# A vision tower's first stage: order of low parts, roots, token copies and weight preparation

## The edit

The first stage is reordered; the arithmetic stays. GpSimd's `norms` does the low parts ahead of the roots. VectorE takes the statistics ahead of the token copy `tok_h`, between the two `x32_out` copies. The permuting, turning and multiplying of the attention weights moves ahead of the group loop, on VectorE and TensorE, and `tok_cols(0)` goes ahead of `tok_rows(2)`. The five remaining pieces are taken at iterations 0, 1, 4, 5 and 6.

```diff
-PREP_AT = (1, 2, 3, 4, 5, 6, 7)
+PREP_AT = (0, 1, 4, 5, 6)
 ...
             def norms(t):
+                for n in scales_at(t):
+                    low_part(n)
                 for n in norms_at(t):
                     roots_of(n)
-                for n in scales_at(t):
-                    low_part(n)
 
             for g in range(GROUPS):
                 norms(g - GROUPS)
-                if g == PREP_AT[4]:
+                if g == PREP_AT[2]:
                     pool.wait_ge(prep_dve, EPS_ADDED)
                     inverse_root(s12[:, :, :], s12[:, :, :]).then_inc(prep_pool, 1)
 ...  VectorE
+            prep_turned()
             ft_copy(0)
+            prep_products()
             for g in range(GROUPS):
                 if g + 1 < GROUPS:
                     ft_copy(g + 1)
                 for n in turns_at(g - GROUPS)[0:1]:
                     x32_out(n, bank[5])
+                for n in norms_at(g - GROUPS):
+                    statistics(n)
                 tok_h(g)
                 for n in turns_at(g - GROUPS)[1:2]:
                     x32_out(n, bank[5])
-                for n in norms_at(g - GROUPS):
-                    statistics(n)
                 if g in PREP_AT:
-                    (prep_turned, prep_products, prep_products_maxima, prep_products_split, prep_vectors, prep_factors,
-                     prep_small)[PREP_AT.index(g)]()
+                    (prep_products_maxima, prep_products_split, prep_vectors, prep_factors, prep_small)[PREP_AT.index(g)]()
 ...  TensorE
             tok_turn_rows(1)
+            prep_turn()
+            tok_cols(0)
             tok_rows(2)
-            tok_cols(0)
+            prep_products()
             for g in range(GROUPS):
 ...
                 if g == PREP_AT[0]:
-                    prep_turn()
+                    turn_maxima(0, 2, PRODUCTS_MAX)
                 elif g == PREP_AT[1]:
-                    prep_products()
+                    spread_maxima(2, MAXIMA_READY)
                 elif g == PREP_AT[2]:
-                    turn_maxima(0, 2, PRODUCTS_MAX)
-                elif g == PREP_AT[3]:
-                    spread_maxima(2, MAXIMA_READY)
+                    prep_vectors()
                 elif g == PREP_AT[4]:
-                    prep_vectors()
-                elif g == PREP_AT[6]:
                     prep_small()
```

## What the kernel has to compute

```python
h = _L0_tok_ref(x, tok_W, tok_b)      # 2-level Haar maps, resized to 8x8, 7 maps @ W + b
h = h + _L0_attn_ref(_layernorm(h), Wq, Wk, Wv, Wo)
#   attn = sigmoid(einsum('bifh,bjfh->bijh', q, k) * 8); relu((attn v) @ Wo)
h = h + _L0_ffn_ref(_layernorm(h), ...)   # layer norm, top 2 of 8, gelu experts
h = h + _L1_attn_ref(_layernorm(h), ...)  # softmax attention, batch norm, relu
h = h + _L1_ffn_ref(_layernorm(h), ...)   # 8 gated experts of three layers
```

## Baseline

| | |
|---|---|
| time, median of 3 | 644.93 us (644.89 to 646.15) |
| profiled execution | 645.54 us, span 643.7 us |
| busy share of the span | PE 84%, VectorE 60%, ScalarE 58%, GpSimd 45% |
| chain that ended last | PE 66%, GpSimd 9%, VectorE 9%, ScalarE 8% |
| granted TensorE clock, 35 to 110 us | 0.50 of full |

### Profiler output for the unedited kernel

The page is one execution under the profiler, slowest core; times in us unless marked ns, Lnnn a source line. Parts: engine busy times, 40 slices in busy tenths (PEclk is TensorE's granted clock), DMA queues, the critical chain, the costliest instruction groups (busy, mean ns, idle before and its releaser), DMA issues.

```text
span 643.7 us, 14467 instructions
## 1 busy us (share of the span) xinstructions
PE 544.0 (84%) x5359; PEld 306.4 (48%) x5359; DVE 384.7 (60%) x1100; ACT 370.2 (58%) x730; POOL 289.4 (45%) x500
## 2 busy tenths in 40 slices
PE   3697647698899999869998999967994878999996
PEld 1264335465677777424343334435872554333332
DVE  1244553645755677336978767755786863556555
ACT  2124343285688888858676677724774754454551
POOL 9342344123566565455666666645223871500000
PEclk9955555697999999898999999967895658999999
DMA  9961121000000004022343153200000000001101
GB/s 182 189 149 34 33 66 49 1 2 2 2 4 2 4 3 138 2 81 79 93 116 119 56 180 115 95 2 1 4 4 0 2 2 0 16 18 24 26 17 34
DMA packets 45718, 31.30 MB, mean 49 GB/s; under 512 B 34160, under 2 KB 35920, under 8 KB 45648
## 3 DMA queue, kind: packets, MB, share of 16 engines
q1 hardware_dynamic: 44592, 29.68, 18.3%
q0 software_dynamic: 1056, 0.68, 0.6%
HBM read 25.90 MB, written 4.46 MB: 47 GB/s over the span
## 4 chain that ended last, share of the span: by engine, by line
PE 66%; POOL 9%; DVE 9%; ACT 8%; issue 5%; DMA 2%; SPq 1%; DVEq 0%; POOLq 0%; ACTq 0%
PE bank L1581 59%; POOL rstd L653 4%; POOL xcat L694 2%; ACT arena L914 2%; PE bank L1699 2%; DMA stage<-in_x_dram 2%; ACT xn L829 2%; ACT x16all L793 1%; PE bank L1719 1%; PE bank L2096 1%; POOL late L725 1%; DVE xn L1230 1%; DVE late L1375 1%; SPq L579 1%; DVE xn L1490 1%
## 5 line engine op out<-in xcount | busy, mean ns | idle before, releaser
L1581 PE MATMUL bank<-x16all,whi 128*128 128x512 f16 (+1 forms) x320 | 112.4, 385 | 3.2 <-ACT arena L914 2.0
L1581 PE MATMUL bank<-x16all,wlo 128*128 128x512 f16 (+1 forms) x320 | 111.1, 380 | 0.0
L914 ACT ACTIVATE arena<-bank,b1c,wscale 128x512 f32<-128x512 f32 x128 | 90.5, 782 | 10.3 <-PE bank L1581 10.2
L725 POOL TENSOR_TENSOR late<-late 128x512 f32<-128x512 f32 x48 | 60.9, 1268 | 58.8 <-DVE late L1375 58.8
L793 ACT ACTIVATE x16all<-bank 128x512 f16<-128x512 f16 (+1 forms) x64 | 38.5, 601 | 84.4 <-PE bank L1699 47.2
L1581 PE MATMUL bank<-arena,w 128*64 128x512 f32 x256 | 65.0, 621 | 4.3 <-DVE late L1375 4.3
L653 POOL TENSOR_TENSOR rstd<-rstd,minus_half 128x4 f32<-128x4 f32 x64 | 66.0, 1032 | 5.0
L1256 DVE COPY arena<-bank 128x512 f32<-128x512 f32 x80 | 52.7, 687 | 23.4 <-PE bank L1581 23.1
L1375 DVE SCALAR_TENSOR_TENSOR late<-bank,cols,stage 128x512 f32<-128x512 f32 x64 | 46.2, 738 | 25.0 <-issue 14.0
L1581 PEld LDWEIGHTS bank<-x16all,whi 128*128 128x128 f16 (+1 forms) x320 | 29.6, 104 | 65.5 <-ACT arena L914 23.8
L694 POOL TENSOR_TENSOR xcat<-xn,xcat 128x256 f16<-128x256 f32 x64 | 43.2, 681 | 30.3 <-ACT xcat L793 30.1
(11 more groups left out here) (233 smaller groups left out, 1019.0 us busy)
## 6 DMA issues: line engine op xcount, KB each, us to landing
stage<-expert_weights SPq DMA_DIRECT2D x128, 128.0 KB, 3.0
stage<-in_x_dram SPq DMA_DIRECT2D x8, 576.0 KB, 7.6
tokens<-late SPq DMA_DIRECT2D x8, 256.0 KB, 2.2
h<-tokens SPq DMA_DIRECT2D x8, 256.0 KB, 3.0
out_dram<-h SPq DMA_DIRECT2D x16, 128.0 KB, 2.0
arena<-in_L_ffn_W_dram SPq DMA_DIRECT2D x2, 256.0 KB
x32all<-in_L_attn_Wo_dram SPq DMA_DIRECT2D x2, 128.0 KB, 6.1
w<-in_L_ffn_W_dram POOLq DMA_DIRECT2D x1, 256.0 KB, 8.7
```

Of the source, the lines that this page charges most:

```text
L725: nc.gpsimd.tensor_tensor(y[:, 0, :], y[:, 0, :], y[:, k, :], ALU.add).then_inc(tree_step, 1)
L914: nc.scalar.activation(gbuf[:, ck.u, e, :], bank_of(ck, "up", f"e{e}")[:, :], ACT.Gelu, bias=b1c[:, e:e + 1], scale=scale_of(wscale, "W1") ...
L1581: return mm(out, lhsT, rhs, start=start, stop=stop)
```

## Measured

The edit saved 3.4% of the run time.

The kernel after takes 621.85 us (median of 4, 621.17 to 621.98) against 644.91 us before (median of 4): a ratio of 0.9662 with a 95% interval of 0.9634 to 0.9690, with 23.1 us between the medians. (The ratio of the two medians themselves is 0.9642 and lies inside that interval.) The forecast was 622.

The account below looks back on a forecast made before the run. The prediction took the first 120 us to be bound by a ring of waits, not by an engine. Its terms, 6 + 1 + 8 + 8, made 23 us less: 622 us, between 613 and 631.

Parts of the forecast that it names:

- the small preparation: Group loop, moved from iteration 7 to 6: iteration 6 about 3.5 us longer, tail 19.5 to about 9.5; net 8 us less.
- The ring: Group loop: with low parts ahead of roots, an iteration falls from 12.4 to 10.3 us; three iterations save about 6 us.
- the earlier statistics: VectorE in the group loop: statistics ahead of the token copy also feed the roots earlier; no separate size given.
- The 1 us: Group loop, where VectorE's splitting of the weights used to sit: about 1 us more saved.
- The prologue: Ahead of the group loop: takes out a 4.4 us wait and the products, 12 us; gives back about 4, net 8 us.
- The attention loop: Attention chunks sharing the new order: roots end about 1 us before they are needed, so nothing lost.

## Looking back

### Why the prediction was right, point by point

**The main cause.** The change took 23.1 us (644.91 to 621.85) out of the first stage: the attention's start moved from 120.21 to 97.36 us, 22.9 us, and from there to the end the two traces differ by under 1 us. By the traces the 22.9 us are 7.7 in three iterations of the group loop (12.4 to 13.6 us each before, 10.3 after), 8.4 from the move of the small preparation (its new iteration 1.3 us longer, the time behind the loop 9.8 shorter) and 6.7 from an earlier first turn, the first turn of a pair of norms in the loop.

Three parts were each undone alone, and the two orders weigh most. With both of them (low parts ahead of roots, statistics ahead of the token copy) put back the kernel took 633.85 us, 12.0 more; with the small preparation back at the last iteration 629.02 us, 7.2 more; with the attention weights' preparation back in the loop, at iterations 0 to 3, 628.77 us, 6.9 more. These sum to 26.1, 3 us more than the change, because the parts do not stand by themselves. Early statistics shorten the time behind the loop by 1.8 us only where the small preparation is gone from it, so these 1.8 us are counted twice. At the first turn the three undone kernels lose 10.4 us together, where the change won 6.7. In the loop it is the other way: where the small preparation fills TensorE's wait, the iteration takes 13.74 us with either order, so the orders' 2 us of that iteration show in none of the three.

**The ring: right in size, wrong in what it was put down to.** The prediction said that an iteration of the group loop is a ring of waits (turns, scaling, high parts, low parts, turns) that the roots lengthen, and that it would fall from 12.4 to 10.3 us. It fell to 10.28 to 10.29. But it named the low parts' place as the cause and the earlier statistics as an extra. Either one does it: with the roots first again and the statistics early the ring was 10.29 us and the time 622.09 us, because the roots end at 62.54, before the high parts; with the statistics late and the low parts first it was 10.3 us as well. Only with both put back was it 12.4 to 12.6. The step missed was to ask when the roots would end if their input came earlier. The 1 us that the prediction added where VectorE's splitting of the weights used to sit is borne out: that iteration took 13.61 us before, and GpSimd's small instructions beside the splitting took up to 1.10 us in place of 0.20.

**The prologue: near its size in the sum, but not by its mechanism.** The prologue is the attention weights' preparation, moved ahead of the group loop. The prediction took 12 us out of the loop, a 4.4 us wait and the products' 7.3, and gave 4 back: 8 us. The first turn came 6.7 us earlier (50.09 to 43.40). But the products did not go: they cost 7.4 us of TensorE in their new place too, still ahead of the first turn. From the same point near 13 us to the first turn, TensorE's idle time fell by 3.2 us (9.8 to 6.5), and another 3.1 us is about as many matmuls (146 before, 149 after) at a higher rate. The prediction had no term for the rate.

Nor is the 6.7 us the prologue's own. The two orders on the old schedule, without any prologue, moved the first turn by 6.0 us, to 44.07. Adding the prologue to that kernel, with the small preparation still last, gave 0.5 us at the first turn and 2.4 us of time (631.40 to 629.02). Without the new orders, the prologue and the moved small preparation brought the first turn to 46.54, 3.6 us earlier. Only against the kernel with the preparation at iterations 0 to 3 is it 7.1 us, and there TensorE idles 2.2 us more before the first turn, while about 4 us are the same matmuls at a slower rate (four transposes in 1.09 us, where the kernel after did them in 0.60 to 0.64). So in these comparisons the prologue saves about 2 us of waiting at most; the rest depends on when TensorE's rate rises. How much of the rate follows from the order of the work, and how much differs from one execution to the next, stays open; the four executions with the preparation at iterations 0 to 3 spread from 624.8 to 629.4 us, those of the kernel after from 621.2 to 622.0.

**The small preparation: right.** The prediction had iteration 6 grow by about 3.5 us over the new ring and the time from the last first turn to the attention fall from 19.5 to 9.5 us. Measured: 13.74 us where the other iterations take 10.3, and 9.36 us where it had been 19.11 (counted to the maxima's turn, about 0.4 us before the row that the prediction counted to). Moved back alone it made 10.29 and 19.11. What the prediction left out is that early statistics also shorten this tail, by 1.8 us (11.17 us with late ones), as they no longer stand between the last copy and the maxima; that is the 2 us by which the kernel with late statistics (623.80 us) is slower.

**The attention loop: right.** It was forecast to lose nothing, though its roots now follow the low parts. A chunk takes 7.66 to 7.67 us of TensorE's chain before and after.

**What made the sum come out so close.** The prediction's terms were 6 and 1 for the ring, 8 for the prologue and 8 for the small preparation; the traces give 7.7, 6.7 and 8.4. The middle one is partly luck: the orders were worth 12.0 us, not 7, because they also bring the first turn forward and shorten the time behind the loop, and the prologue was worth less than 8 in the comparisons that change little else. In the sum the two errors nearly cancel. Behind the attention's start the profiled execution lost 1.3 us in the first chunk and won 2.6 in the third, both in TensorE's rate. Of the 2.6 us 0.9 are these 16 matmuls of the scores, behind the same wait, before and after:

```profile
151.53 1.98 PE L1581 MATMUL bank<-arena,x32all 64*64 64x256 f32 x16 [1.13 <-DVE arena L1256]
...
129.93 1.09 PE L1582 MATMUL bank<-arena,x32all 64*64 64x256 f32 x16 [1.13 <-DVE arena L1257]
```

In the other six kernels, one trace each, this group took 1.09 us in two and 1.88 to 1.99 in four; whether the change has a part in it is not shown. The agreement to a fraction of a microsecond is luck.

### What to carry to other kernels

Where engines pass work around in a ring, ask of each in-order engine which piece of its queue is due next iteration only, and put the piece that closes the ring ahead of it; giving the late piece its input earlier can do the same, and one of the two may be enough. Work that must be done once is cheapest where the busiest engine waits anyway: here it cost 3.4 us in the loop and 9.8 us between the loop's end and the next stage's start. Parts of a change that are undone one at a time need not sum to the change. Where each covers for the other they sum to less: the two orders put back one by one cost 0.2 and 2.0 us, together 12.0. Where one gains only beside the other they sum to more, as the early statistics do behind the loop. And a kernel without a part is only as good a measure as what takes its place: two kernels without the prologue had their first turn at 44.07 and at 50.51 us.

### What was not expected of the hardware

TensorE's rate decides several microseconds of this stage. The granted clock in the profile's rows is 0.50, the lower of the two levels (1.2 GHz), from 50 to 95 us of the kernel after, where a group of eight f16 turns takes 1.03 us; at the higher level (2.4 GHz, granted clock 1.00) the same group took 0.62 us in the kernel with the preparation at iterations 0 to 3 (50.51). The rows of the first stretches do not show it: this is the answer by stretches of the kernel after, with busy us and counts by engine, then the granted clock, the DMA share and GB/s.

```profile
18.00:35.00 17.00, 16.52 (x91) 11.14 (x91) 7.49 (x30) 3.12 (x6) 3.53 (x8) 1.00 0.91 165
35.00:50.00 15.00, 10.92 (x76) 6.22 (x75) 10.05 (x46) 7.68 (x20) 7.70 (x15) 0.72 0.60 159
50.00:65.00 15.00, 10.32 (x75) 6.35 (x75) 6.47 (x29) 8.78 (x23) 6.71 (x14) 0.50 0.23 56
```

From 18 to 35 us it says 1.00, yet the four transposes at 25.60 take 1.09 us and those at 36.86 take 0.60. Early in a run the duration of a known instruction is the better witness than the clock column. The Trainium skill, "TensorE: Matmul & The Clock Gate", Part 1, says that the clock has two levels, 1.2 and 2.4 GHz, that the slow one is the default until TensorE has been busy, and that where it rises varies from run to run of one kernel. The durations agree: the slow one stands first in every trace, and it rose at 31 us in the kernel after and at about 49 us in the one with the preparation at iterations 0 to 3. A rise can be lost again: in the kernel before two 128x512 matmuls took 2.08 us at 23.52 and 1.12 at 27.98, then came the 4.40 us wait for the permuted weights, and behind it the weights' eight transposes took 1.12 us, with a granted clock of 0.50 from 34 us on. With both new orders on the old schedule that wait was 2.96 us, and the eight transposes behind it took 0.71.

The ring is a matter of queues. In the kernel before, the low parts began in the very slot behind the roots, with their input ready 1.9 us earlier. The Trainium skill, "TensorE: Matmul & The Clock Gate", gives in its first table that GpSimd, like ScalarE and VectorE, takes its instructions strictly in their order; the traces here agree.

GpSimd also ran slower beside VectorE's splitting of the weights. A pair of low parts took 2.35 us there in place of 1.29 (the kernel before with both new orders, 63.30), and in the kernel before an instruction of the roots 1.10 us in place of 0.20 (73.40). No run here changed the splitting alone, so the reason is not shown.
